# Local attentions: the two key blocks' weights added on GpSimd ahead of the product of ones

### What does this kernel compute?

```python
def local_attention(q, k, v):
    b, h, n, d = q.shape
    w = n // WINDOW                               # WINDOW = 64
    bq = q.reshape(b, h, w, WINDOW, d) * QK_SCALE
    ...
    bk, bv = (look_around(bk), look_around(bv))   # the block before, and its own
    ...
    sim = jnp.einsum('bhwid,bhwjd->bhwij', bq, bk)
    mask = (i < j) | (i > j + WINDOW) | (j == -1)
    sim = jnp.where(mask, -jnp.finfo(sim.dtype).max, sim)
    attn = jax.nn.softmax(sim, axis=-1)
    out = jnp.einsum('bhwij,bhwjd->bhwid', attn, bv)
```

### What does the change do?

Before, the ones are multiplied with all 448 columns of `pr`, interleaved with the products with the values. Now GpSimd adds, in slots 0 and 2 between `qn` and `tc`, the two key blocks' weights of each of the three later query blocks into a new buffer `both` (128x384, f32, for a group). TensorE makes all 16 products with the values first, then waits for the sum, then multiplies the ones with the 64 columns of the first query block and with the 192 summed columns: 8 matmuls in place of 16. Each of the 16 value products stays as it was.

```diff
+        both = sb("both", [P, LA_GROUPS, 2, (NB - 1) * D64])
...
+                    if live(i, 4) and x % 2 == 0:
+                        u, g = LA_GROUPS * (row0 + i - 4) + x // 2, x // 2
+                        pool.wait_ge(s.la_prob, u + 1)
+                        twice = pr[:, g, :, D64:COLS].rearrange("p e (j h t) -> p e j h t", h=2, t=D64)
+                        nc.gpsimd.tensor_tensor(both[:, g, :, :].rearrange("p e (j t) -> p e j t", t=D64),
+                                                twice[:, :, :, 0, :], twice[:, :, :, 1, :], ALU.add).then_inc(s.la_summed, 1)
+                        pool.wait_ge(s.la_summed, u + 1)
                     if live(i, 0):
...
                 for j in range(NB):
                     lo, n = j * D64, min(2 * D64, L - j * D64)
-                    for at, total in ((0, False), (L, True)):
-                        for e in range(2):
-                            for c in range(2):
-                                half = slice(64 * c, 64 * c + 64)
-                                one = k.cf("ones", 0, D64)[half, :] if total else V[half, r % VSLOTS, j, 2 * g + e, :]
-                                m = nc.tensor.matmul(ps[64 * e:64 * e + 64, 2 + c, at + lo:at + lo + n], one,
-                                                     pr[half, g, e, 2 * lo:2 * lo + n], start=(j == 0 and not total),
-                                                     stop=(j == NB - 1 and total), skip_group_check=True)
+                    for e in range(2):
+                        for c in range(2):
+                            half = slice(64 * c, 64 * c + 64)
+                            nc.tensor.matmul(ps[64 * e:64 * e + 64, 2 + c, lo:lo + n], V[half, r % VSLOTS, j, 2 * g + e, :],
+                                             pr[half, g, e, 2 * lo:2 * lo + n], start=(j == 0), stop=False,
+                                             skip_group_check=True)
+                pe.wait_ge(s.la_summed, u + 1)
+                for e in range(2):
+                    for c in range(2):
+                        half = slice(64 * c, 64 * c + 64)
+                        nc.tensor.matmul(ps[64 * e:64 * e + 64, 2 + c, L:L + D64], k.cf("ones", 0, D64)[half, :],
+                                         pr[half, g, e, 0:D64], start=False, stop=False, skip_group_check=True)
+                for e in range(2):
+                    for c in range(2):
+                        half = slice(64 * c, 64 * c + 64)
+                        m = nc.tensor.matmul(ps[64 * e:64 * e + 64, 2 + c, L + D64:2 * L], k.cf("ones", 0, D64)[half, :],
+                                             both[half, g, e, :], start=False, stop=True, skip_group_check=True)
                 m.then_inc(s.la_attended, 1)
```

More of the change, by code:

```diff
@@ L2773, in __init__ @@
         self.la_prob = new("la_prob")
+        self.la_summed = new("la_summed")
         self.la_attended = new("la_attended")
```

### What did one profiled run look like?

How to read it: one execution, slowest core, us unless ns; L and a number is a source line. 1 busy time by engine, 2 the same in 40 slices (tenths; PEclk the granted TensorE clock), 3 DMA queues, 4 the chain that set the end, 5 groups by cost and what they waited for, 6 DMA issues and landing times. The chain is left out here.

```text
span 2392.2 us, 69239 instructions
## 1 busy us (share of the span) xinstructions
PE 1996.8 (83%) x28845; PEld 1265.2 (53%) x28845; DVE 1405.7 (59%) x2804; ACT 1129.5 (47%) x1836; POOL 729.8 (31%) x759
## 2 busy tenths in 40 slices
PE   4577899985969999777689989558998948999998
PEld 1232577772426777523455559425555415676765
DVE  5544788845357887354577745547775054556652
ACT  5542466653326666433356644325665441333333
POOL 0201667731046766201233103522120022222220
PEclk8788899998979999988689999769999976899997
DMA  3000000000000000000454621224441013343340
GB/s 133 0 0 0 2 3 3 3 3 1 0 0 3 3 3 3 2 1 5 136 130 114 154 53 34 75 57 96 96 96 40 0 41 113 110 129 131 117 143 14
DMA packets 93701, 122.39 MB, mean 51 GB/s; under 512 B 9376, under 2 KB 80384, under 8 KB 90048
## 3 DMA queue, kind: packets, MB, share of 16 engines
q1 hardware_dynamic: 91352, 113.84, 16.8%
q0 software_dynamic: 2048, 4.20, 0.6%
HBM read 67.62 MB, written 49.15 MB: 49 GB/s over the span
## 5 line engine op out<-in xcount | busy, mean ns | idle before, releaser
L1555 ACT ACTIVATE at_pr<-ps 128x768 f32<-128x768 f32 x256 | 203.9, 811 | 92.7 <-PE ps L1456 87.7
L944 POOL TENSOR_TENSOR la_tc<-la_ta,la_tb 128x512 f32<-128x512 f32 x128 | 162.7, 1271 | 113.4 <-DVE la_tb L1240 109.3
L961 PE MATMUL ps<-w_l0f,la_hs 128*128 128x512 f32 x256 | 154.5, 688 | 45.1 <-DVE la_tb L1240 38.6
L1880 ACT ACTIVATE at_pr<-ps 128x640 f32<-128x640 f32 x128 | 90.0, 703 | 192.9 <-PE ps L1783 192.9
L1922 DVE TENSOR_REDUCE at_m<-ps 128x2 f32<-128x512 f32 (+3 forms) x256 | 113.4, 485 | 110.1 <-PE ps L1783 106.9
L1600 DVE TENSOR_REDUCE at_m<-ps 128x2 f32<-128x512 f32 x256 | 174.1, 680 | 0.0
L2173 POOL TENSOR_TENSOR at_parts<-at_ta,at_tb 128x512 f32<-128x512 f32 x64 | 81.2, 1269 | 249.6 <-DVE at_tb L2163 245.6
L931 POOL TENSOR_TENSOR la_qn<-la_tc,la_rn 128x512 f32<-128x512 f32 x128 | 133.9, 1046 | 52.9 <-issue 37.0
L1599 DVE TENSOR_REDUCE at_m<-ps 128x2 f32<-128x256 f32 x256 | 107.7, 421 | 67.9 <-PE ps L1456 63.7
L1456 PE MATMUL ps<-cast 64*64 64x256 bf16 x2048 | 146.8, 277 | 0.0
L1238 DVE TENSOR_TENSOR la_ta<-ps,la_tab 128x512 f32<-128x512 f32 x128 | 88.1, 689 | 96.6 <-ACT la_sq L1164 96.6
(11 more groups left out here) (377 smaller groups left out, 4860.3 us busy)
## 6 DMA issues: line engine op xcount, KB each, us to landing
scratch_latent<-at_parts SPq DMA_DIRECT2D x32, 640.0 KB
at_qs<-scratch_latent SPq DMA_DIRECT2D x32, 320.0 KB
at_ks<-scratch_latent SPq DMA_DIRECT2D x32, 320.0 KB
scratch_alibi<-at_parts SPq DMA_DIRECT2D x32, 192.0 KB
at_ks<-scratch_alibi SPq DMA_DIRECT2D x32, 192.0 KB
scratch_rope<-at_parts SPq DMA_DIRECT2D x32, 192.0 KB
at_ks<-scratch_rope SPq DMA_DIRECT2D x32, 192.0 KB
w_l0f<-in_l0f SPq DMA_DIRECT2D x2, 1689.5 KB, 16.0
```

Source lines behind the costliest of these rows:

```text
L944: nc.gpsimd.tensor_tensor(tc[:, x, :], ta[:, x % 2, :], tb[:, x % 2, :], ALU.add).then_inc(s.la_tc, 1)
L961: nc.tensor.matmul(ps[:, 0, :], hs[:, i % QSLOTS, t * P:(t + 1) * P], w("wq" if p < 2 else "wk"), start=True, stop=True).then_inc(s.la_pro ...
L1555: nc.scalar.activation(pr[:, p % RING, :, :], ps[:, at:at + 2, 0:384], ACT.Exp, scale=scale).then_inc(s.at_prob, 1)
```

### What were the times without the change?

| | |
|---|---|
| median of 3 runs | 2389.61 us (2384.55 to 2393.91) |
| the profiled execution | 2394.02 us, its span 2392.2 us |
| TensorE, matmuls | 1996.8 us busy, 83% |
| VectorE | 1405.7 us busy, 59% |
| ScalarE | 1129.5 us busy, 47% |
| GpSimd | 729.8 us busy, 31% |
| `values` with the values, 2048 matmuls | 100.4 us busy |
| `values` with the ones, 2048 matmuls | 93.3 us busy |

### Faster or slower?

Run time went up by 1.6%.

The changed kernel takes 2428.18 us (median of 9 runs, 2420.47 to 2441.27) against 2386.99 us for the kernel before (10 runs), a ratio of 1.0165 with a 95% interval of 1.014 to 1.019: 41 us slower.

A forecast was written before the change was run, and what follows sets the result against it. TensorE was taken to bound the full steps: 1.5 us lost a row over 12 to 13 full rows in each attention, +37 us, and -3 us in draining steps give 2424 us, between 2408 and 2437 us, with chance 0.86 for slower.

The forecast's parts named there:

- TensorE sets the pace in the full steps, so a wait of it counts one for one: Full steps of both attentions: TensorE busy 30.00 of 30 us, so work removed shortens and new waits lengthen the time directly.
- The sum comes behind `qn`, not when the exponentials are there: GpSimd, slots 0 and 2: the 0.95 us sum follows `qn` in program order, ending at 463.01 and 471.61.
- `qn` slides along with TensorE and is not overtaken: GpSimd's `qn` follows TensorE's earlier products through VectorE, so TensorE's waits delay it too; no size of its own.
- The way to 2367 us: Rival: `qn` and sum come ahead of waiting TensorE, gaining 0.36 us for each of 64 groups, 23 us; faster given 0.06.
- 0.36 us gained a group by columns: TensorE's products of a group, 1.70 us: the ones fall from 0.85 to 0.49 us with 256 of 448 columns.
- 1.0 and 0.5 us lost a group, 1.5 a row, for 12 to 13 rows in each attention, +37 us: Full steps: ones end at 463.60 against 462.59 in the first group, 472.20 against 471.70 in the second; +37 us in all.
- -3 us in the draining steps, where the ones' gain roughly stands: Draining steps, GpSimd nearly idle: the gain from the shorter ones roughly remains, -3 us.
- GpSimd's 1.9 us of added work fit its idle time: GpSimd in a full step, busy 20.95 of 30 us: the added 1.9 us of sums cost nothing themselves.

### Why was the prediction right?

The main cause: in the full steps of the local attentions, those with rows at every stage, TensorE has no idle time to speak of (30.00 of 30 us busy), and the change makes it wait in the midst of every group's products for a GpSimd sum that starts only when `qn`, the GpSimd operation ahead of it in its program, has ended. In the changed kernel TensorE stands without a matmul for 0.7 us and 1.2 us before the ones in a row's step. The ones begin 1.68 and 2.20 us behind the group's first value product, where they begin 0.82 us behind it when nothing has to be waited for. The step grew from 18.11 to 19.80 us. With the sum moved ahead of `qn` and nothing else changed, the kernel took 2388.9 us, not 2428.2 us. With the sum made behind `qn` but read by nobody, and TensorE's products as before, it took 2389.0 us. With the new products and no sum at all, a part of the denominators left out, it took 2370.8 us. So neither the added work on GpSimd nor the new products cost the 41 us; the wait does.

2424 us, between 2408 and 2437 us, were forecast and 2428.18 us measured. The forecast was +34 us on 2389.61 us, the median of three runs of the kernel before; its median of ten is 2386.99 us, so the change cost 41 us. The forecast is 7 us short of that; as a time it is only 4 us short, for the base was 3 us too high. Step by step:

- **TensorE sets the pace in the full steps, so a wait of it counts one for one.** It held. The two groups' growth, 0.58 and 1.10 us, makes 1.68 of the step's 1.69 us.
- **The sum comes behind `qn`, not when the exponentials are there.** It held. They were done 2.5 us before the sum began in slot 2, and 3.6 us in slot 0, where GpSimd even stood idle for 1.16 us with its next operation, `qn`, not ready to go. It did not pass over the blocked `qn` to the sum behind it, whose input was ready.
- **`qn` slides along with TensorE and is not overtaken.** It held: `qn` of slot 0 still starts at the same moment as the value products, 475.45 and 475.44, as before the change (460.90 and 460.89). The way to 2367 us, with the sum in time, did not come.
- **0.36 us gained a group by columns.** Nearly: 0.33 us, as a group's products take 1.37 us, not 1.70, in the kernel with the sum ahead of `qn`. The kernel with the short ones and no sum at all took 19 us less than the kernel before, which took 2390.0 us beside it.
- **1.0 and 0.5 us lost a group, 1.5 a row, for 12 to 13 rows in each attention, +37 us.** The 37 us came out, by other factors. The loss is 1.10 and 0.58, together 1.69 us by the length of the step, mostly because 0.60 us pass from the ones to the output product and not the 0.49 put down for them. The sum of 384 columns took 0.99 us, not the 0.95 that the plain sum of 512 gives by size, and its two hand-overs took 0.08 and 0.05 us, not 0.1 each. There are fewer such steps: from the first division of an attention to the one that ends its full steps the trace grows from 208.0 to 226.9 us in each of the two, 37.7 us together, as much as 11 steps of 1.69 us in each.
- **-3 us in the draining steps, where the ones' gain roughly stands.** This step missed. The last nine divisions by VectorE in the second attention, from the first start to the last, took 61.64 us before (945.57 to 1007.21) and 61.84 us after (986.17 to 1048.01); those of the first attention took 61.47 us before and 63.92 us after. That is +2.7 us in place of -3, and makes up most of the difference between +34 and +41 us. The ones' gain is there when nothing is added: with no sum at all the two stretches took 59.8 us in the second attention and 59.6 us in the first, 1.8 us less than before each. Beside that kernel the changed one is, in the second attention, 1.5 us longer in the first interval between divisions, whose group still has a `qn` ahead of its sum while TensorE stands idle for 1.3 us. It is 0.5 us longer in the last one, whose sum starts only when the exponentials are done and holds the ones up behind it; the six between are equal. In the first attention the first three intervals are 2.0, 1.0 and 0.3 us longer, and the last 1.0 us. There the granted clock was 0.61 between 517.2 and 521.3 us, after TensorE had stood idle for 1.3 us before the ones, and the output products took 3.00 us where they took 1.99 us in the second attention. What part the clock has in the miss was not separated.

```profile
990.78 0.34 PE L1044 MATMUL ps<-la_pr,conf 64*64 64x64 f32 x8 [1.31 <-POOL la_both L946]
...
1041.96 1.00 PE L1037 MATMUL ps<-la_pr,la_v 64*64 64x128 f32 x32 [1.01 <-ACT la_pr L1153]
1042.05 1.00 POOL L946 TENSOR_TENSOR la_both<-la_pr 128x384 f32<-128x384 f32 x1 [1.65 <-ACT la_pr L1153]
1043.11 0.34 PE L1044 MATMUL ps<-la_pr,conf 64*64 64x64 f32 x8
```

- **GpSimd's 1.9 us of added work fit its idle time.** It held where the change put it: with the sum made there and read by nobody the kernel took 2389.0 us, beside 2390.0 us for the kernel before. But it is a matter of place. Moved ahead of `qn`, the sum in slot 0 cost the step 0.6 us, by the trace through VectorE. With a sum in slot 0 alone, the other group's denominators left in part, the kernel took 2386.1 us and a small VectorE product took 0.77 us in place of 0.18; with one in slot 2 alone it took 2373.0 us and the product 0.18 us.

### What carries over to other kernels?

Before moving a reduction from a full engine to an idle one, look at which instruction stands ahead of it there and what that one waits for. The consumer waits for that chain, not for the data. Here three sevenths of the ones' columns saved, worth 19 us by themselves, turned into a loss of 41 us. One move of a few lines took the loss away, but brought no gain: 2388.9 us beside 2390.0 us for the kernel before. A wait in the midst of a stage in which an engine is busy throughout is the dearest place for one; judge the idle engine's share last. And look at what the new work stands beside: here it held up a VectorE operation of 0.18 us on which the next stage hung.

### What did the runs show of the hardware?

In these traces a small VectorE operation with both inputs in SBUF that started while GpSimd worked on SBUF ended when GpSimd's did. The difference of 128x16 numbers in the changed kernel ran from 475.52 to 476.54, as `qn` ended at 476.51. It took the same 1.02 us beside `qn` in the kernel before, so this hold is no part of the loss. In a draining step, with GpSimd idle, the same line took 0.17 us:

```profile
1006.75 0.17 DVE L1229 TENSOR_TENSOR la_m<-la_nm,la_nb 128x16 f32<-128x16 f32 x1
```

In the kernel with the sum ahead of `qn` the product for the norms was held in the same way until the sum's end, 0.77 us in place of 0.18. An operation of VectorE with one input, in SBUF, was held too: the `vc` of 128x32 numbers began at 457.23 beside `inv`, which ended at 457.48, and took until 457.53, 0.30 us in place of 0.18. It was held in the kernel with a sum in slot 2 alone as well, a median 0.31 us, and that kernel took 2373.0 us, so it is not this hold that costs. VectorE's rotation, which reads one input from PSUM and one from SBUF, was not held beside `qn` in the kernel with both sums ahead of it:

```profile
451.09 1.04 POOL L939 TENSOR_TENSOR la_qn<-la_tc,la_rn 128x512 f32<-128x512 f32 x1
...
451.33 0.69 DVE L1255 TENSOR_TENSOR la_ta<-ps,la_tab 128x512 f32<-128x512 f32 x1 [0.92 <-ACT la_sq L1181]
```

The Trainium skill, in SBUF — State Buffer, Who interferes with whom, says that a VectorE instruction with two SBUF inputs contends with a GpSimd instruction that reads SBUF, and that the one issued second is blocked until the first has finished. The traces agree, at 0.77 us (both kernels with the sum ahead of `qn` in slot 0) and 1.02 us against 0.18 and 0.17. That this hold is the whole way by which the sum in slot 0 gives the gain back was read from the trace and fits the two runs with one sum each; a kernel with the sum there and VectorE's product freed from it was not run. By an estimate from the rows, `rn` would then be done at 459.82 and `qn` could begin at 459.99, 0.25 us behind the value products, against 0.22 us in the kernel with no sum.
